# The 64-row rests of an expert's up product, issued bank by bank instead of alternating between the two halves of the array

## What was changed

The two loops around the 64-row rests change places. Before, the order over bank i and column block q is (q0 i0), (q0 i1), (q1 i0), (q1 i1), (q2 i0), (q2 i1); after, it is all three q of bank 0 and then all three q of bank 1. The semaphore of each bank is raised by its own last matmul, as before. Nothing else differs.

```diff
-            for q in range(CPB):
-                for i in range(2):
+            for i in range(2):
+                for q in range(CPB):
                     rows = slice(D2 * i, D2 * i + D2)
                     last = pe.matmul(PH[:, banks[i], q * P:(q + 1) * P], up_rest(j, s, pair, i, q), XGT[rows, s, 1, :],
                                      start=False, stop=True, skip_group_check=True)
-                    if q == CPB - 1:
-                        last.then_inc(done[i], 1)
+                last.then_inc(done[i], 1)
```

## What the kernel has to compute

```python
h = silu(x @ w1[e]) * (x @ w3[e])     # mixture 0; w1, w3: 192 x 768
h = gelu(x @ w_fc[e].T + b_fc[e])     # mixture 1 (relu or gelu without bias in 2 and 3)
y = h @ w2[e]                         # 768 x 192
```

## The kernel as it stood

| what | value |
|---|---|
| time, median of 3 runs | 1293.03 us (1279.59 to 1303.35) |
| time of the profiled execution | 1280.59 us |
| span of the profiled execution | 1278.5 us |
| TensorE matmuls, busy | 945.5 us (74%), 5552 records |
| TensorE weight loads, busy | 717.7 us (56%) |
| VectorE, GpSimd, ScalarE, busy | 635.0, 402.6, 248.7 us |

### One profiled run, no edit

The page is one execution under the profiler, slowest core; times in us unless marked ns, Lnnn a source line. Parts: engine busy times, 40 slices in busy tenths (PEclk is TensorE's granted clock), DMA queues, the critical chain, the costliest instruction groups (busy, mean ns, idle before and its releaser), DMA issues.

```text
span 1278.5 us, 17235 instructions
## 1 busy us (share of the span) xinstructions
PE 945.5 (74%) x5552; PEld 717.7 (56%) x5552; DVE 635.0 (50%) x1681; ACT 248.7 (19%) x547; POOL 402.6 (31%) x528
## 2 busy tenths in 40 slices
PE   5727666879997699687899382388799496777672
PEld 4413333448996489554699261266698374454452
DVE  2579999843332422295322440273321465666664
ACT  0252222101111134231111010022122321121211
POOL 0035555322331235230454300000353000366662
PEclk9755556669999689886899785598899678799996
DMA  7170000155773358204376001021384004155542
GB/s 205 41 303 0 0 0 0 64 203 195 283 254 116 154 192 285 88 1 164 112 269 240 16 20 38 9 112 68 103 286 151 31 1 149 50 184 172 176 145 94
DMA packets 44496, 158.95 MB, mean 124 GB/s; under 512 B 18779, under 2 KB 23698, under 8 KB 34844
## 3 DMA queue, kind: packets, MB, share of 16 engines
q1 hardware_dynamic: 34012, 146.18, 32.6%
q0 software_dynamic: 10432, 12.11, 3.4%
HBM read 149.08 MB, written 19.51 MB: 132 GB/s over the span
## 4 chain that ended last, share of the span: by engine, by line
PE 43%; DVE 12%; POOL 8%; issue 7%; DMA 6%; SPq 4%; ACT 1%; POOLq 1%; DVEq 0%
PE PY L1115 12%; PE PH L1099 10%; PE PH L1104 6%; SPq L1888 3%; POOL XIN L1008 2%; POOL moe_outputs L1017 2%; PE PY L1562 2%; DMA arena<-moe_outputs 2%; PE PH L1785 2%; POOL hrstd L1509 1%; PE PG L735 1%; DVE stats L421 1%; DMA XIN<-moe_inputs,in_row 1%; PE PH L451 1%; PE PY L1701 1%
## 5 line engine op out<-in xcount | busy, mean ns | idle before, releaser
L1115 PE MATMUL PY<-arena,hT 128*128 128x192 f32 x1050 | 198.6, 337 | 19.8 <-DVE hT L1417 19.8
L1115 PEld LDWEIGHTS PY<-arena,hT 128*128 128x128 f32 x1050 | 170.8, 192 | 45.8 <-issue 37.2
L583 PE MATMUL PH<-arena,ident 128*128 128x296 f32 x192 | 108.9, 725 | 54.2 <-DVE arena L654 54.2
L1099 PE MATMUL PH<-XGT,arena 128*128 128x128 f32 x1056 | 138.2, 282 | 8.3 <-DVE XGT L1091 3.4
L1123 DVE COPY out_rows<-PY 128x192 f32<-128x192 f32 x104 | 37.2, 358 | 209.9 <-PE PY L1115 209.6
L1008 POOL DMA_INDIRECT XIN<-moe_inputs,in_row x104 | 109.1, 1049 | 92.1 <-POOL in_row L1005 87.8
L1017 POOL DMA_INDIRECT moe_outputs<-out_rows,out_row x104 | 107.0, 1029 | 91.9 <-POOL out_row L1014 91.9
L1099 PEld LDWEIGHTS PH<-XGT,arena 128*128 128x128 f32 x1056 | 128.1, 196 | 12.9 <-issue 10.9
L443 POOL TENSOR_TENSOR rstd<-var_eps,minus_half 128x5 f32<-128x5 f32 x13 | 15.4, 1184 | 332.6 <-DVE var_eps L427 181.3
L583 PEld LDWEIGHTS PH<-arena,ident 128*128 128x128 f32 x192 | 55.8, 319 | 107.2 <-DVE arena L654 92.3
L723 POOL TENSOR_TENSOR arena<-arena 128x592 f32<-128x592 f32 x48 | 87.3, 1822 | 69.1 <-DVE arena L646 39.6
(11 more groups left out here) (308 smaller groups left out, 1432.9 us busy)
## 6 DMA issues: line engine op xcount, KB each, us to landing
arena<-in_m_w SPq DMA_DIRECT2D x37, 1152.0 KB, 5.3
arena<-in_m_w SPq DMA_DIRECT2D x17, 1729.0 KB, 7.5
arena<-in_m_w SPq DMA_DIRECT2D x33, 675.0 KB, 4.0
arena<-in_m_w SPq DMA_DIRECT2D x17, 1155.0 KB, 5.6
arena<-bc_rows SPq DMA_DIRECT2D x4, 2368.0 KB, 16.5
arena<-moe_outputs SPq DMA_DIRECT2D x11, 480.0 KB, 4.3
arena<-in_patches SPq DMA_DIRECT2D x3, 640.0 KB, 6.8
moe_outputs<-zeros POOLq DMA_DIRECT2D x1, 1920.0 KB, 15.3
```

The source lines that it names most:

```text
L583: last = pe.matmul(o[h], ident[:, :], HC[:, k, h * HF:(h + 1) * HF], start=False, stop=True, skip_group_check=True)
L1099: pe.matmul(PH[:, banks[i], q * P:(q + 1) * P], up_weight(j, s, pair, i, q), XGT[:, s, 0, :], start=(q == 0), stop=False, skip_group_check ...
L1115: last = pe.matmul(PY[:, s % 2, 0:D], HID[:, s, m, :], down_weight(j, s, m), start=(m == 0), stop=(m == CHUNKS[j] - 1))
```

## Forecast, written ahead of the run

It took TensorE to bound the kernel where the change acts: 0.47 us more in each of 88 products, 41 us on a time of 1293 us, was its one costed term. It predicted 1332 us, range 1313 to 1351.

## On the chip

Change in run time: +3.0%.

| what | before | after |
|---|---|---|
| time, median of 4 runs each | 1288.63 us (1279.59 to 1303.35) | 1324.33 us (1318.92 to 1329.19) |
| time of the profiled execution | 1280.59 us | 1324.96 us |
| span of the profiled execution | 1278.5 us | 1323.1 us |
| mean granted clock of the profiled execution | 0.809 | 0.791 |

The ratio is 1.030, with a 95% interval of 1.0216 to 1.0384: 28 to 49 us slower. The median of before is now over four runs, one more than ahead of the prediction.

The account below looks back on a forecast made before the run.

Parts of the forecast that it names:

- TensorE alone bounds the products: In mixture 2 the chain that ended last is matmuls alone, so longer rests land in the time almost in full.
- the rests overlap because they use different halves of the array: In the alternating order neighbouring rests run on both halves: twelve take 0.87 us, against 1.34 us for whole-array records.
- only the seam between the banks can overlap: Bank by bank, three matmuls in a row want the same half; rests take the whole array's pace, 0.47 us more per product.
- The 1.34 us: Expected time of a product's twelve rests bank by bank, the whole array's pace of 112 ns each, against 0.87 us before.
- The prediction's bounds: Loss in the products' rests between 26 us (about 0.3 us per product) and 59 us (0.67 us per product).
- bank 0 would be ready earlier for ScalarE: Side remark on the products: bank 0 is ready earlier, but no ScalarE wait is on the chain; no size given.
- The prediction's rival: Rests' pace comes from being half as tall: 72 ns stays, time stays 1293 us; chance of within 2% 0.18.
- The term of 41 us: Cost of the rests over all products: 88 products at 0.47 us more each.

## Review

### Why the prediction came out

The change made the kernel slower by a ratio of 1.030 (1.0216 to 1.0384). An up product here multiplies 128 rows of the contraction on the whole array and then the 64-row rests, twelve records, those of its first bank (bank 0) on one half of the array's rows and those of its second (bank 1) on the other. The main cause is shown: issued bank by bank, the first rest of the second half begins 331 ns after that of the first instead of 7 ns, a product's rests take 1.19 us instead of 0.87, and in 88 products that is 28.3 us of TensorE time. In the stretch of the third mixture that was followed, the chain that ended last has nothing but TensorE on it. With the rests bank by bank in the first two mixtures alone they cost 16.5 us, in the next two alone 11.8 us. What the kernel lost beyond the products came with a lower granted clock, whose cause is open.

Point by point:

- That TensorE alone bounds the products, and a loss there lands almost in full, held. The product stages of the four mixtures grew by 28.0 us, the busy time of the rests by 28.3.
- That the rests overlap because they use different halves of the array held. With all of them put on one half, in the old order and with the banks still alternating, a product's rests took 1.53 us, and the rests' busy time rose by 59.7 us.
- The Trainium skill, page "TensorE: Matmul & The Clock Gate", section "The mechanism", has matmuls on different groups of rows run concurrently with starts about 4 ns apart; the trace before agrees that they run side by side, with starts 7 ns apart.
- That bank by bank "only the seam between the banks can overlap", so that the twelve rests take the pace of the whole array, was the step that failed. It gave 1.34 us for a product and 41 us in all; 1.19 us and 28.3 us were measured. A record of the other half does not wait for all that stand before it: the seventh record of a product began with the third. So the middle of a product still has both halves working. The 1.34 us left out two things that pull against each other: with no overlap at all the rests took 1.53 us, and the overlap that the new order keeps saves 0.34 us of that.
- The same section of that page of the Trainium skill has matmuls start strictly in the order of the program. The measurement differs and decides: three records of the second half, at 331, 544 and 656 ns, began ahead of the first half's last at 660 ns.
- The prediction's bounds were the better sums. The lower one, some 0.3 us for a product and 26 us, let the seam overlap and is near the 28.3 us of the change; the upper one, 59 us, added a cost at the start and is what no overlap at all cost, 59.7 us.
- That bank 0 would be ready earlier for ScalarE, said beside the sum, did not come about: the record that raises its semaphore begins 660 ns after the product's first rest in both orders, and bank 1's at 991 ns instead of 667.
- That the time comes from the number of changes of half, which the prediction did not weigh, is out: with two changes in place of five, the second half's first record fifth, the rests were busy for 84.9 us against 84.2, and the kernel took 0.9965 of the time before (0.9918 to 1.0012).
- The prediction's rival, that half-height rests keep 72 ns each in any order, is out as well: bank by bank they had 1.19 us / 12 = 99 ns, on one half alone 1.53 us / 12 = 128 ns.
- The term of 41 us was 13 us too large, and the predicted total of 1332 us still came near the measured 1324 us by luck. In the two profiles another 16.6 us came from outside the products, which the prediction did not name: 12.5 us in the mixer between the second and the third mixture, where the mean clock was 0.64 for 0.77, and 5.6 us behind the fourth, less 1.5 us elsewhere. With the new order in the first two mixtures alone that mixer took 96.1 us again, as before; with all rests on one half 108.9 us. So that part is not shown to be the change's. The lower end of the interval, 28 us, is what the products explain.

### What to carry to other kernels

Products with a contraction of 64 rows on the two halves of the array run side by side when both halves have work early; read it from the busy time of the group and the starts of its records, since the duration of one (293 and 291 ns here) and the most in flight at once (six in both orders, in the stretches read) show nothing. The order need not alternate strictly: with the second half's first record fifth nothing was lost, and with it seventh the half started 331 ns late. When one stage of a profile is longer and its other engines were busy as before, look at its granted clock ahead of any other reason, and take the cost of a change from the lines that it touches.

### What the runs showed of the hardware that was not expected

- TensorE begins matmuls of different halves out of the order of the program: bank by bank, the second half's first record, seventh in the program, began 6 ns after the third; in an order where it stands fifth, 13 ns after the first. Both fit a reach of four records; the only other order with both halves has it third, 7 ns after the first, so the reach is argued from two points.
- The first step between the records of a half is 213 ns in a product's rests, the later ones about 112, and both halves pay the first step side by side when they start together. On one half alone twelve records and the step to the next group took 1532 ns (median of 85 products), on two in the old order 868.
- A mixer in which nothing was changed took 96 us at a mean clock of 0.77 in four profiles of six, and 109 us at 0.64 in two.
